# Digcn stages of a graph network: the three bias products of a graph in three row groups of TensorE

## What was changed

A bias now occupies only 32 rows of the array: its high part lies in row 0 and its low part in row 1 of a row group of 32. The three biases of a digcn stage lie in row groups 0, 1 and 2 of one slot. In a digcn step the three bias products are issued one behind the other after the scores, into three banks, and the projections no longer begin with one; the waits for the three banks' readers of graph c-1 stand in front of them. The attention and exp_gnn stages keep their bias product in its place, with 32 rows. During setup the bias rows are split in a tile of their own and copied to their places by small DMAs: eight for the first stage ahead of the first loads of x, sixteen at the end of the first stage for the others.

```diff
--- before.py
+++ after.py
@@ -24,7 +24,9 @@
 HEADS, HEAD = 12, 32
 HV = HEAD + 1
 NB = 13
-LO_ROW = 32
+ROWS = 32
+BIAS_SLOT = {0: (0, 0), 1: (0, 1), 2: (0, 2), 7: (1, 0), 8: (1, 1), 9: (1, 2), 10: (2, 0), 11: (2, 1), 12: (2, 2),
+             3: (3, 0), 5: (3, 1), 6: (3, 2)}
 NG = 11
 
 fp32 = mybir.dt.float32
@@ -86,13 +88,20 @@
         self.lowtri = self.sb("lowtri", [128, 128])
         self.ones = self.sb("ones", [128, 128], fp32r)
         self.scalars = self.sb("scalars", [128, len(SCALARS)])
-        self.bias = self.sb("bias", [128, NB, D], fp32r)
+        self.bias = self.sb("bias", [128, 4, D], fp32r)
         self.gain = self.sb("gain", [128, NG, D])
         self.w_raw = self.sb("w_raw", [128, 4, KT, D])
         self.w_hi = self.sb("w_hi", [128, 2, 4, KT, D], fp32r)
         self.w_lo = self.sb("w_lo", [128, 2, 4, KT, D], fp32r)
         self.banks = [ctx.enter_context(nc.psum_tensor(f"bank{i}", [128, 512], fp32)) for i in range(8)]
 
+    def bias_product(self, pe, out, m):
+
+
+        slot, group = BIAS_SLOT[m]
+        rows = slice(ROWS * group, ROWS * (group + 1))
+        return pe.matmul(out, self.ones[rows, :], self.bias[rows, slot], start=True, stop=False)
+
     def scalar(self, k):
         return self.scalars[:, k:k + 1]
 
@@ -136,28 +145,42 @@
 
 
 
-FIRST, OTHERS = slice(0, 3), slice(3, NB)
-
-
-def bias_hi(core, act, raw, rows):
-    act.wait_ge(core.sem("bias_clear"), 1 if rows is FIRST else 2)
-    for p in (0, LO_ROW):
-        act.activation(core.bias[p:p + 1, rows], raw[p:p + 1, rows], ACT.Copy).then_inc(core.sem("bias_hi"), 1)
-
-
-def bias_lo(core, dve, raw, rows):
+FIRST, OTHERS = (0, 1, 2, 3), (5, 6, 7, 8, 9, 10, 11, 12)
+SPAN = {FIRST: slice(0, 4), OTHERS: slice(5, NB)}
+SPLIT = {FIRST: slice(0, 4), OTHERS: slice(4, NB - 1)}
+
+
+def bias_hi(core, act, raw, split, rows):
+    for p in (0, ROWS):
+        act.activation(split[p:p + 1, SPLIT[rows]], raw[p:p + 1, SPAN[rows]], ACT.Copy).then_inc(core.sem("bias_hi"), 1)
+
+
+def bias_lo(core, dve, raw, split, rows):
     dve.wait_ge(core.sem("bias_hi"), 2 if rows is FIRST else 4)
-    p = slice(LO_ROW, LO_ROW + 1)
-    dve.tensor_tensor(core.bias[p, rows], raw[p, rows], core.bias[p, rows].bitcast(fp32), ALU.subtract)\
-        .then_inc(core.sem("bias_ready"), 1)
-
-
-
-def setup_sync(core, sp, raw):
-
-    for p in (0, LO_ROW):
+    p = slice(ROWS, ROWS + 1)
+    dve.tensor_tensor(split[p, SPLIT[rows]], raw[p, SPAN[rows]], split[p, SPLIT[rows]].bitcast(fp32),
+                      ALU.subtract).then_inc(core.sem("bias_lo"), 1)
+
+
+def place_bias(core, sp, split, rows):
+
+    sp.wait_ge(core.sem("bias_clear"), 1)
+    sp.wait_ge(core.sem("bias_lo"), 1 if rows is FIRST else 2)
+    for k, m in enumerate(rows):
+        slot, group = BIAS_SLOT[m]
+        for part in range(2):
+            p = ROWS * group + part
+            sp.dma_start(core.bias[p:p + 1, slot].bitcast(fp32),
+                         split[part * ROWS:part * ROWS + 1, SPLIT[rows].start + k].bitcast(fp32))\
+                .then_inc(core.sem("bias_first" if rows is FIRST else "bias_others"), 16)
+
+
+def setup_sync(core, sp, raw, split):
+
+    for p in (0, ROWS):
         sp.dma_start(raw[p:p + 1], core.bias_in.unsqueeze(0)).then_inc(core.sem("bias_loaded"), 16)
     core.load_weights(sp, 0)
+    place_bias(core, sp, split, FIRST)
 
 
 def setup_gpsimd(core, pool):
@@ -178,19 +201,18 @@
     pool.memset(core.ones[:, :].bitcast(fp32), 1.0).then_inc(s("ones"), 1)
 
 
-def setup_scalar(core, act, raw):
+def setup_scalar(core, act, raw, split):
 
     act.wait_ge(core.sem("bias_loaded"), 2 * 16)
-    bias_hi(core, act, raw, FIRST)
+    bias_hi(core, act, raw, split, FIRST)
     for m in range(WEIGHTS[0][1]):
         core.split_hi(act, 0, m)
 
 
-def setup_vector(core, dve, raw):
-
-    for rows in (FIRST, OTHERS):
-        dve.memset(core.bias[:, rows].bitcast(fp32), 0.0).then_inc(core.sem("bias_clear"), 1)
-    bias_lo(core, dve, raw, FIRST)
+def setup_vector(core, dve, raw, split):
+
+    dve.memset(core.bias[:, :, :].bitcast(fp32), 0.0).then_inc(core.sem("bias_clear"), 1)
+    bias_lo(core, dve, raw, split, FIRST)
     for m in range(WEIGHTS[0][1]):
         core.split_lo(dve, 0, m)
     dve.wait_ge(core.sem("consts"), 8 + len(SCALARS))
@@ -276,7 +298,8 @@
         z = sb("z", [128, 2, D])
         t = sb("t", [128, 2, D])
         y = sb("y", [128, 2, D])
-        bias_raw = sb("bias_raw", [LO_ROW + 1, NB, D]) if n == 0 else None
+        bias_raw = sb("bias_raw", [ROWS + 1, NB, D]) if n == 0 else None
+        bias_split = sb("bias_split", [ROWS + 1, NB - 1, D], fp32r) if n == 0 else None
         o = sb("o", [128, 2, D])
         sm = sb("sm", [128, 2, 32])
         MX, NM, ES, DS, RS, RI, DG = range(7)
@@ -290,7 +313,7 @@
             @block.sync
             def _(sp):
                 if n == 0:
-                    setup_sync(core, sp, bias_raw)
+                    setup_sync(core, sp, bias_raw, bias_split)
                 result, event = (o, "o") if closing else (y, "y")
 
                 def body(K, c):
@@ -315,6 +338,9 @@
                         sp.wait_ge(S("y"), T("y", K, c + 1 - U))
                         sl = (c + 1) % U
                         sp.dma_start(res[:, sl], tile_of(res_src, K, c + 1)).then_inc(S(f"residual{sl}"), 16)
+                    if n == 0 and isinstance(K, int) and K == LAST and c == U + 3:
+                        place_bias(core, sp, bias_split, OTHERS)
+                        sp.wait_ge(core.sem("bias_others"), 16 * 2 * len(OTHERS))
                 steps(sp, body, 4, head=3)
                 for i in range(2):
                     sp.wait_ge(S(f"stored{i}"), T(f"stored{i}", LAST, U - 1) * 8)
@@ -323,12 +349,20 @@
             def _(pe):
                 pe.wait_ge(core.sem("consts"), 8 + len(SCALARS))
 
+                def biases(K, c):
+
+                    if isinstance(K, int) and K == 0 and c == 0:
+                        pe.wait_ge(core.sem("ones"), 1)
+                        pe.wait_ge(core.sem("bias_first"), 16 * 2 * len(FIRST))
+                    pe.wait_ge(S("hL_lo"), T("hL_lo", K, c - 1))
+                    pe.wait_ge(S("hR_lo"), T("hR_lo", K, c - 1))
+                    pe.wait_ge(S("self"), T("self", K, c - 1))
+                    for m, bank in ((0, bL), (2, bR), (1, bH)):
+                        core.bias_product(pe, bank[:, 0:D], bias + m)
+
                 def project(K, bank, m, c):
                     if isinstance(K, int) and K == 0 and c == 0:
                         pe.wait_ge(core.sem(f"w_lo{m}"), core.uses(n, m))
-                        pe.wait_ge(core.sem("bias_ready"), 1)
-                        pe.wait_ge(core.sem("ones"), 1)
-                    pe.matmul(bank[:, 0:D], core.ones[:, :], core.bias[:, bias + m], start=True, stop=False)
                     for kt in range(KT):
                         last = mm3(pe, bank[:, 0:D], [v[:, c % 2, kt] for v in xT],
                                    [wh[:, m, kt], wl[:, m, kt]], False, kt == KT - 1)
@@ -342,15 +376,14 @@
                             last = pe.matmul(bS[:, 0:N], xT32[:, c % 2, kt], xT32[:, c % 2, kt],
                                              start=kt == 0, stop=kt == KT - 1)
                         last.then_inc(S("scores"), 1)
+                        biases(K, c)
                         pe.wait_ge(S("xT_lo"), T("xT_lo", K, c))
-                        pe.wait_ge(S("hL_lo"), T("hL_lo", K, c - 1))
                         project(K, bL, 0, c).then_inc(S("hL_ps"), 1)
                     if is_live(K, c - 1):
                         pe.wait_ge(S("delta"), T("delta", K, c - 1))
                         pe.wait_ge(S("eT"), T("eT", K, c - 2))
                         pe.transpose(bE[:, 0:N], delta[:, (c - 1) % 2], core.ident[:, :]).then_inc(S("eT_ps"), 1)
                     if is_live(K, c):
-                        pe.wait_ge(S("hR_lo"), T("hR_lo", K, c - 1))
                         project(K, bR, 2, c).then_inc(S("hR_ps"), 1)
                     if is_live(K, c + 1):
                         pe.wait_ge(S(f"loaded{(c + 1) % U}"), B("loaded", K, c + 1, U, 16))
@@ -361,7 +394,6 @@
                                                 core.ident[:, :])
                         last.then_inc(S("xT_ps"), 1)
                     if is_live(K, c):
-                        pe.wait_ge(S("self"), T("self", K, c - 1))
                         project(K, bH, 1, c).then_inc(S("self_ps"), 1)
                     if is_live(K, c - 1):
                         pe.wait_ge(S("eT_lo"), T("eT_lo", K, c - 1))
@@ -376,12 +408,12 @@
             @block.scalar
             def _(act):
                 if n == 0:
-                    setup_scalar(core, act, bias_raw)
+                    setup_scalar(core, act, bias_raw, bias_split)
 
                 def body(K, c):
                     core.next_split(act, core.split_hi, n, K, c)
                     if n == 0 and isinstance(K, int) and K == LAST and c == U + 1:
```

(10 more changed lines are left out.)

## The computation

```python
def digcn(h, adj, W_left, b_left, W_self, b_self, W_right, b_right, g, beta):
    a = softmax(h @ h.T / sqrt(384))
    delta = a * adj
    attn = delta / (delta.sum(-1, keepdims=True) + 1e-10)
    h_left = h @ W_left.T + b_left
    h_self = h @ W_self.T + b_self
    h_right = h @ W_right.T + b_right
    ctx = triu(attn, 1) @ h_left + diag(attn)[:, None] * h_self + tril(attn, -1) @ h_right
    return relu(layernorm(ctx) * g + beta)

x = layernorm(x + digcn(x, adj, ...))            # stage 0
x = layernorm(x + attention(x, ...))             # stage 1, has a bias on v
x = layernorm(x + exp_gnn(exp_gnn(x, ...), ...)) # stages 2 and 3, one bias each
x = layernorm(x + digcn(digcn(x, ...), ...))     # stages 4 and 5
```

## Where the time went without the edit

| quantity | value |
|---|---|
| median of 3 runs | 3183.91 us (3183.53 to 3184.43) |
| time of the profiled execution | 3184.81 us |
| its span | 3182.7 us |
| mean granted TensorE clock | 0.974 |
| PE busy | 3016.2 us (95%), 22592 instructions |
| PE weight loads busy | 2937.7 us (92%) |
| DVE busy | 2213.9 us (70%) |
| ACT busy | 1802.5 us (57%) |
| POOL busy | 1956.3 us (61%) |
| DMA queue q1 | 205636 packets, 239.99 MB, 24.6% of 16 engines |

### One profiled run, no edit

How to read it: one execution, slowest core, us unless ns; L and a number is a source line. 1 busy time by engine, 2 the same in 40 slices (tenths; PEclk the granted TensorE clock), 3 DMA queues, 4 the chain that set the end, 5 groups by cost and what they waited for, 6 DMA issues and landing times. The chain is left out here.

```text
span 3182.7 us, 75526 instructions
## 1 busy us (share of the span) xinstructions
PE 3016.2 (95%) x22592; PEld 2937.7 (92%) x22592; DVE 2213.9 (70%) x6921; ACT 1802.5 (57%) x4952; POOL 1956.3 (61%) x2914
## 2 busy tenths in 40 slices
PE   8999995999999997999996999996999997999998
PEld 8999994999999987999996999996999997999997
DVE  6777774777777774666664777775666665777776
ACT  5555554877887773444442555553555554555555
POOL 4666664788888883555563666664444444566665
PEclk9999997999999998999998999998999998999999
DMA  4332222222222212222212332322221121222222
GB/s 158 90 91 88 88 80 67 62 62 66 66 63 60 66 44 78 67 66 63 67 51 83 97 92 91 94 85 73 64 63 60 61 63 61 80 88 87 88 91 65
DMA packets 205726, 241.12 MB, mean 76 GB/s; under 512 B 22850, under 2 KB 203074, under 8 KB 205506
## 3 DMA queue, kind: packets, MB, share of 16 engines
q1 hardware_dynamic: 205636, 239.99, 24.6%
HBM read 164.40 MB, written 75.50 MB: 75 GB/s over the span
## 5 line engine op out<-in xcount | busy, mean ns | idle before, releaser
L241 PE MATMUL bank<-w_hi,xTh 128*128 128x384 f32 x2304 | 777.4, 337 | 0.0
L242 PE MATMUL bank<-w_lo,xTh 128*128 128x384 f32 x2304 | 776.6, 337 | 0.0
L243 PE MATMUL bank<-w_hi,xTl 128*128 128x384 f32 x2304 | 774.8, 336 | 0.0
L241 PE MATMUL bank<-xTh,w_hi 128*128 128x256 f32 x1728 | 502.4, 291 | 2.1 <-DVE xTl L1133 1.2
L243 PE MATMUL bank<-xTh,w_lo 128*128 128x256 f32 x1728 | 491.6, 284 | 0.0
L242 PE MATMUL bank<-xTl,w_hi 128*128 128x256 f32 x1728 | 491.5, 284 | 0.0
L241 PEld LDWEIGHTS bank<-w_hi,xTh 128*128 128x128 f32 x2304 | 436.4, 189 | 0.0
L242 PEld LDWEIGHTS bank<-w_lo,xTh 128*128 128x128 f32 x2304 | 434.3, 188 | 0.0
L243 PEld LDWEIGHTS bank<-w_hi,xTl 128*128 128x128 f32 x2304 | 434.0, 188 | 0.0
L1054 ACT ACTIVATE e<-a,hs 128x128 f32<-128x128 f32 x768 | 298.0, 393 | 114.1 <-DVE hs L1147 114.1
L241 PEld LDWEIGHTS bank<-xTh,w_hi 128*128 128x128 f32 x1728 | 334.3, 193 | 2.9 <-DVE xTl L1133 2.5
(11 more groups left out here) (166 smaller groups left out, 8286.9 us busy)
## 6 DMA issues: line engine op xcount, KB each, us to landing
x<-scratch SPq DMA_DIRECT2D x320, 192.0 KB, 2.4
scratch<-o SPq DMA_DIRECT2D x192, 192.0 KB, 1.9
res<-scratch SPq DMA_DIRECT2D x192, 192.0 KB, 2.4
adj<-adj SPq DMA_DIRECT2D x384, 64.0 KB, 2.0
scratch<-y SPq DMA_DIRECT2D x128, 192.0 KB, 1.9
x<-x SPq DMA_DIRECT2D x64, 192.0 KB, 2.5
res<-x SPq DMA_DIRECT2D x64, 192.0 KB, 2.3
out<-o SPq DMA_DIRECT2D x64, 192.0 KB, 1.9
```

The source lines that it names most:

```text
L241: pe.matmul(out, lhs[0], rhs[0], start=first, stop=False)
L242: pe.matmul(out, lhs[0], rhs[1], start=False, stop=False)
L243: return pe.matmul(out, lhs[1], rhs[0], start=False, stop=last)
```

## Forecast, written ahead of the run

The prediction took TensorE, busy for 95% of the span, to bound the three digcn stages. Its terms, -54 + 6 + 5.5, about -42 us, gave 3142 us, 8 times in 10 between 3108 and 3168 us.

## On the chip

New time over old: 1.0269, so slower.

The changed kernel took 3270.07 us (median of 4, 3269.34 to 3271.11), beside 3184.17 us for the kernel before (3183.53 to 3185.49) in the same comparison: a ratio of 1.0269, 95% interval 1.0252 to 1.0287. The forecast was 3142 us. The kernel became 86 us slower instead of 42 us faster.

The account below looks back on a forecast made before the run.

Parts of the forecast that it names:

- TensorE is the bound, and what leaves or enters its queue shows in the time.: Three digcn stages: TensorE busy for 95% of the span, no idle between matmuls, so whatever leaves its queue leaves the time.
- The change acts in the digcn stages.: Gain counted only in the three digcn stages, 192 graphs; no term for bias products of the attention and exp_gnn stages.
- Row groups overlap, so three products take one stream and two short starts, 0.24 us.: Digcn bias triple: one stream of about 0.16 us and two starts of 0.04 us, rate from the attention scores.
- So 0.28 us a graph are gained, 54 us in all.: Digcn graphs: three ordinary places, 0.52 us, replaced by one 0.24 us group; 0.28 us times 192 graphs, 54 us.
- The 0.09 us after fp32 passes stay, paid by the first projection matmul.: Digcn projections: a bias product's extra 0.09 us (0.26 against 0.17) come from the fp32-to-rounded change and pass to the next matmul.
- The earlier waits for the banks are met.: Digcn step: the earlier wait for the previous graph's self product copy is met; six context matmuls and the scores lie between.
- The setup costs 11.5 us.: Sync queue: eight small copies delay the first transpose about 6 us; sixteen after the first stage add some 5.5 us.
- On the other side it would be 3195 us, if the row groups didn't overlap.: Digcn triples: one group's weights wait for another's stream, only fixed costs remain, about 3195 us; slower had chance 0.06 overall.

## Review

### Why the prediction was wrong

The kernel went from 3184.17 to 3270.07 us. The main cause is that the change also moved the 192 bias products of the attention and exp_gnn stages, which have no partner to run beside, from full-height passes into 32-row passes between full-height ones. With these alone put back to full height the kernel took 3208.7 us, so they cost 61 us of the 86. Each makes TensorE change from full height to a part of it and back: in an exp_gnn stage 0.91 us instead of 0.53 us pass from the start of the product ahead of the bias product to the start of the second one behind it, 0.38 us more.

Point by point:

- *TensorE is the bound, and what leaves or enters its queue shows in the time.* This held in the main. The share of busy time stayed at 95%, and the longer distances in the queue came out as time, but for some 12 us (below).
- *The change acts in the digcn stages.* This was the step that failed first and cost most. The sum had no term for the one-line edit of the bias product in the attention and exp_gnn stages. The three stages grew by 19.0, 23.3 and 18.7 us. The diff changes the operands' rows there, and this was put at nothing without a reason.
- *Row groups overlap, so three products take one stream and two short starts, 0.24 us.* This step failed too. The overlap is real: three products in three groups held the queue for 0.37 us, a single one in one group for 0.37 us as well, and six for 0.54 us. What was missed is the price at the two edges. By the forecast, 1.09 us should pass from the scores to the second projection matmul; it was 1.41 us. Of the 0.32 us between, 0.17 us lie in front of the group, 0.13 us in its own place and 0.02 us in that of the matmul behind it. The scores of the attention stage, from which the rate was taken, are 24 short passes in a row, where the edges are a small part of the sum; a group of three has nearly nothing to spread them over. The far edge stood in the trace of the kernel before: the full-height matmul right behind those 24 passes held its place for 0.28 us, not 0.17 us.
- *So 0.28 us a graph are gained, 54 us in all.* The measured gain is negative: with the triples in 32 rows and the single products in full height the kernel took 3208.7 us, with the same order and all of them in full height 3199.97 us, so that the triples lost 8.7 us where 54 us were to be gained. From the scores to the second projection matmul 1.41 us pass with the 32-row triple and 1.36 us with three full-height products. Against the kernel before (1.02 us), the two saved places, 0.35 us, went into 0.39 us of edges and spacing.
- *The 0.09 us after fp32 passes stay, paid by the first projection matmul.* This held for two of the three projections: behind the transposes of x, for one, that matmul now lasts 0.42 us, as the bias product did in its place. Ahead of the left projection the group of three stands behind the fp32 scores instead.
- *The earlier waits for the banks are met.* This held. Grouping the products in full height took 3199.97 us, leaving them in their old places 3198.07 us, with overlapping intervals.
- *The setup costs 11.5 us.* The mechanism was right and the size nearly so: the setup alone cost 14.3 us. The first transpose started at 16.84 us instead of 9.47 us (forecast 6 us later), because the split bias rows were ready at about 9 us and the eight copies took 5.04 us to issue (forecast: ready at about 8 us, and 0.3 to 0.5 us a copy). With the setup alone, the wait at the first x of the second stage was 8.1 us longer (forecast 5.5 us); in the changed kernel the sixteen copies ahead of it took 10.02 us to issue.
- *On the other side it would be 3195 us, if the row groups didn't overlap.* The time went to that side by another way, and 75 us past it, though the groups overlap.

The parts add up: 14.3 us for the setup, 1.9 us (within the noise) for the new place, 8.7 us for the triples in 32 rows, 61.0 us for the single products, together 85.9 us.

That it is the change of height, and not the short product, was shown twice. With each triple issued twice the time rose by only 36.6 us, 0.19 us a graph, with both edges as wide as before. And a product of 64 rows pays the same: with the single products in 64 rows instead of 32 the kernel took 3275.21 us, beside 3185.55 us for the kernel before, no better than 3270.07 us. The trace of the weight loads shows what goes with it: around a single product in an exp_gnn stage the loads at both edges start together with their own matmul instead of 0.18 us ahead, and the weight loads stand idle for 0.25 us before the near one and for 0.19 us before the far one. Why the loads don't start earlier, no trace shows. The Trainium skill, page "TensorEngine Tiling (Array Packing)", section "Tiling Modes", states that changing the tiling mode, and not only the tile, drains the engine. The traces agree as far as they go: two changes of height around one product cost 0.38 us here, and two more tiles in the same mode cost nothing that can be seen (0.37 us for one product, 0.37 us for three). The Trainium skill, page "TensorEngine Tiling (Array Packing)", section "Performance Considerations", names a contraction of 32 or 64 as the case for row tiling; with a single product between full-height ones, the 61 us above were lost by it.

By the timeline each single product costs 0.38 us, 73 us for 192, while 61.0 us were measured. The two traces show where the other 12 us are given back. Between the bias products of graphs 5 and 59 the time of a graph grew from 10.24 to 10.61 us in the attention stage, from 7.01 to 7.40 us in the first exp_gnn stage and from 7.07 to 7.39 us in the second, 69 us if it held for all 64 graphs. In the second exp_gnn stage every other graph's first context product, which held its place for 0.25 us before, holds it for 0.18 us now, which gives part of it back. The other 8 us are missing in the ten graphs at the two ends of each stage, the only ones in which TensorE sits idle: its idle time in the three stages, 87.1 us before, is 82.3 us after, and over the last five graphs of the attention stage the mean granted clock was 0.84 before and 0.88 after. Why that one context product was slow before, and why the clock differed there, stays open.

### What to carry to other kernels

Before packing short products into row groups, count the changes of height in TensorE's queue, not the products: going into a part of the height and back cost about 0.38 us around 384-column products here, over the full-height place of 0.17 us that the product had anyway. A triple saves two such places and didn't pay for it, by 0.045 us a graph. A single product saves none: leave it in full height with zero rows, or put it in a run of short passes that is there already (that was not tried here). A larger group should gain: six short products in three groups took 1.58 us from the scores to the second projection matmul, and six in full height would take 1.87 us (an estimate, the 1.36 us measured for three and three more places of 0.17 us). And where a diff touches a shared helper, price every caller, also those that it isn't about.

### What the runs showed of the hardware that was not expected

- A single 32-row product of 384 columns between full-height passes holds its place for 0.37 us, against 0.18 us in full height; the next matmul holds its own for 0.28 us instead of 0.17 us, and 0.08 us are lost in front. The loads of the weights at both edges start with their matmul, not 0.18 us ahead of it.
- Products of three row groups cost no more than one, 0.37 us, and a second set behind them 0.17 us.
- A 64-row product costs what a 32-row product does (0.92 us against 0.91 us for the same four instructions).
- Small copies of one row inside SBUF took 0.63 us each to issue from the sync queue (5.04 us for eight, 10.02 us for sixteen), more than the 0.53 us of a 192 KB load of x in the same stretch (1.05 us for two).
